# A Fourier vision tower whose last spectral layer is not turned back to pixels

### Which function is being tuned?

```python
for i in range(4):
    x1 = _fourier_layer(v, W1, W2)            # rfft2, 24x12 modes mixed over channels, irfft2
    x2 = jnp.einsum('bcxy,cd->bdxy', v, w_w[i]) + w_b[i][None, :, None, None]
    v = x1 + x2
    mean, var = jnp.mean(v, axis=(0, 2, 3), keepdims=True), jnp.var(v, axis=(0, 2, 3), keepdims=True)
    v = (v - mean) * jax.lax.rsqrt(var + BN_EPS) * bn_g[i] + bn_b[i]
    if i < 3:
        v = jax.nn.relu(v)
h = jnp.squeeze(jnp.einsum('bcxy,cu->bxyu', v, q_w) + q_b)
h = h + attention(_layernorm(h))
# router: top 2 of 64 experts, softmax gates
h = h + sum over e of gate[:, e] * (relu(xf @ W1[e] + b1[e]) @ W2[e] + b2[e])
```

### What was edited?

The last layer is no longer turned back to pixels before its norm. During the forward transform of the third layer, the Gram matrix of the pixels is summed on TensorE (`gram_of`). The mean and variance of the last layer come from this matrix and from sums over modes, before (`plain`) and after (`mixed`) mixing. The old pixels are multiplied by the last channel product and projection folded into one 32-row weight, and the modes, projected to one channel, are turned back alone (`xlow`, `tlow`) and added to the pixels read back. Pixels are sent to DRAM four images at a time, as they come. The weights of the first 64 slots are loaded as one block; the first product of an expert uses half of the rows, two experts in one tile, and ScalarE and VectorE share its bias and ReLU. The negation of weight rows is one ScalarE instruction over all partitions. The diff, cut:

```diff
 (TensorE, forward of the third layer)
+                def gram_of(j):
+                    for i in range(4):
+                        pe.wait_ge(vt_ready, (l * JN + j) * 4 + i + 1)
+                        for k in range(16):
+                            o, m = (i % 2) * 1024 + k * 64, slice((k % 2) * 64, (k % 2 + 1) * 64)
+                            w = vt[:, (2 * j + i // 2) % 3, o:o + 64]
+                            last = pe.matmul(PD[1][m, 0:64], w, w, start=(j == 0 and i == 0 and k < 2),
+                                             stop=(j == JN - 1 and i == 3 and k > 13))
...
                 for j in range(JN + 1):
                     if j < JN:
+                        if single:
+                            gram_of(j)
                         rows(j)
                     if j >= 1:
                         columns(j - 1)
...
 (TensorE, last layer)
-            mixing(LAYERS - 1)
-            inverse(LAYERS - 1, False)
-            norm(LAYERS - 1)
+            def plain(k):
...
+                for v in range(2):
+                    o = (k % 3) * 1024 + v * 512
+                    pe.matmul(banks[:, o:o + 384], cur[:, 0:128], spec[:, k, v * 12:v * 12 + 12, :], start=True,
+                              stop=True).then_inc(x_full, 1)
+            def mixed(k):
+                pe.wait_ge(x_taken, 2 * k + 2)
+                for v in range(2):
+                    o = (k % 3) * 1024 + v * 512
+                    pe.matmul(banks[:, o:o + 384], cur[:, 0:128], spec[:, k, v * 12:v * 12 + 12, :], start=True, stop=False)
+                pe.wait_ge(w_ready, (LAYERS - 1) * STEPS + k + 1)
+                w = wlast[k].rearrange("p (x n) -> p x n", x=KX)
+                for t in range(2):
+                    if t == 1:
+                        pe.wait_ge(m_turn, k + 1)
+                    for x_ in range(12):
+                        for h in range(2):
+                            r, v = slice(h * 64, (h + 1) * 64), (t + h) % 2
+                            o, kx = (k % 3) * 1024 + v * 512 + x_ * 32, v * 12 + x_
+                            last = pe.matmul(banks[r, o:o + 32], w[r, kx, :], spec[r, k, kx, :], start=False, stop=(x_ == 11))
+                    last.then_inc((m_turn, v_full)[t], 1)
+            for k in range(3):
+                plain(k)
...
+            mixed(0)
+            mixed(1)
+            plain(3)
+            mixed(2)
+            plain(4)
...
+            mixed(3)
+            plain(5)
+            mixed(4)
+            mixed(5)
...
+            pe.matmul(PD[1][:, 208:240], wlt, qs, start=True, stop=True).then_inc(p_full, 1)
 (the product of `qscaled` with the pixels is as before)
+            for k in range(6):
+                for j in range(JN):
+                    o = banks[:, j * 24 + k * 4:j * 24 + k * 4 + 4]
+                    pe.matmul(o, vlow[k][:, j * 128:(j + 1) * 128], qs[:, 0:4], start=True, stop=False)
+                    for q in range(QG):
+                        last = pe.matmul(o[q * 32:(q + 1) * 32], spec[:, k, :, j * 4 + q], minus_p, start=False, stop=True)
+            last.then_inc(p1_full, 1)
+            pe.wait_ge(p1_ready, 2)
+            for j in range(JN):
+                for r in range(2):
+                    for q in range(QG):
+                        m, o = slice(q * 32, (q + 1) * 32), (4 + q) * 512 + (j // 4) * 128
+                        last = pe.matmul(banks[(j % 4) * 32:(j % 4) * 32 + 12, o:o + 128], xlow[m, j, r, :],
+                                         txl[m, r * 128:(r + 1) * 128], start=(r == 0), stop=(r == 1))
+            last.then_inc(tl_full, 1)
+            pe.wait_ge(tl_ready, 1)
+            for h in range(2):
+                for x2 in range(2):
+                    for t in range(2):
+                        for q in range(QG):
+                            for i in range(4):
...
+                                last = pe.matmul(banks[q * 32:(q + 1) * 32, o:o + 64], w, tyl[r, t * 64:(t + 1) * 64],
+                                                 start=(t == 0), stop=(t == 1))
 (VectorE)
+            def plain_out(k):
...
+                    dve.bn_stats(sx[:, 2 * k + v, :], banks[:, o:o + 384]).then_inc(x_taken, 1)
+            def sum_out(k):
...
+                    dve.bn_stats(sv[:, 2 * k + v, :], banks[:, o:o + 384]).then_inc(v_taken, 1)
...
+            dve.wait_ge(low_full, 1)
+            step(dve.tensor_tensor(r4, r4, banks[:, 0:2048]..., ALU.add))
 (ScalarE)
-                    for h in range(2):
-                        w = wslot[i % 4][h * 64 + 32:h * 64 + 64].rearrange("p (m r o) -> p m r o", m=24, r=2)[:, :, 0, :]
-                        act.activation(w, w, ACT.Copy, scale=-1.0).then_inc(w_ready, 1)
+                    w = wslot[i % 4].rearrange("p (m r o) -> p m r o", m=24, r=2)[:, :, 0, :]
+                    act.activation(w, w, ACT.Copy, scale=bn[:, 14:15]).then_inc(w_ready, 1)
 (queue of SyncE)
+            sp.wait_ge(g_done, 1)
+            for i in range(2, STEPS):
+                sp.dma_start(wlast[i], fw[LAYERS - 1, i]).then_inc(wl_in[i - 2], 16)
...
-            sp.wait_ge(b_free, B0 + LAYERS * BL - BF + JN * 2 + 2)
-            for r in range(4):
-                sp.dma_start(pv[r], proj[r * 32:r * 32 + QG, :, :, :]).then_inc(pixels_sent, 16)
+            for j in range(JN):
+                sp.wait_ge(b_free, B0 + LAYERS * BL - BF + j * 2 + 4)
+                for r in range(4):
+                    sp.dma_start(pv[r][:, j], proj[r * 32:r * 32 + QG, j, :, :]).then_inc(pixels_sent[j // 4], 16)
...
+            sp.wait_ge(low_full, 1)
+            for n in range(4):
+                sp.dma_start(pool_[:, 9216 + n * 2048:11264 + n * 2048], w_first[:, n * 2048:(n + 1) * 2048]).then_inc(first_sent, 16)
...
+            for n in range(SLOT_TILES - EXPERTS):
...
+                sp.dma_start(w12[:, n, :], w_two[e, :, :].rearrange("e p n -> (e p) n")).then_inc(wd_in[n // 4], 16)
+                sp.dma_start(w1_all[EXPERTS // 2 + n // 2][r, :], w_one[e, :, :].rearrange("e p n -> (e p) n")).then_inc(wd_in[n // 4], 16)
 (TensorE, experts)
+            def turn(g):
...
+                for k in range(2):
+                    last = pe.transpose(PA[g % 2][:, k * 128:(k + 1) * 128], xg[:, g % 4, k * 128:(k + 1) * 128], ident[:, :])
+            def hidden(g):
...
                 for k in range(4):
+                    r, o = slice((k % 2) * 64, (k % 2 + 1) * 64), slice(k // 2 * 128, (k // 2 + 1) * 128)
+                    last = pe.matmul((PB, PD)[g % 2][k % 2][:, o], w1_all[2 * g + k // 2][r, :], xgt[r, g % 2, o], start=True,
+                                     stop=True)
```

More of the change, by code:

```diff
@@ L344, in weights @@
[L344 to L355, removed]
@@ L363, in _ @@
                                                           max_val=EXPERTS - 1)[1]
+            for n in range(SLOT_TILES - EXPERTS):
+                r, e = slice((n % 2) * 64, (n % 2 + 1) * 64), bass.ds(es[n], 1)
+                sp.dma_start(w12[:, n, :], w_two[e, :, :].rearrange("e p n -> (e p) n")).then_inc(wd_in[n // 4], 16)
+                sp.dma_start(w1_all[EXPERTS // 2 + n // 2][r, :], w_one[e, :, :].rearrange("e p n -> (e p) n")).then_inc(wd_in[n // 4], 16)
             sp.wait_ge(scattered, 32 * 16)
[L365 to L378, removed]
+            for g in range(GROUPS):
+                if g > 3:
+                    sp.wait_ge(xg_turned, g - 3)
+                tokens(g)
             sp.wait_ge(sum_ready, 2)
@@ L413, in _ @@
                                             xn[:, t * 64:(t + 1) * 64], None).then_inc(scattered, 16)
[L415 to L424, removed]
+            for g in range(GROUPS):
+                pool.wait_ge(yg_ready, g + 1)
+                pool.dma_start(slots_y[g * 512:(g + 1) * 512, :].rearrange("(k p) n -> p k n", k=4),
+                               yg[:, g % 4, :].rearrange("p (k n) -> p k n", k=4)).then_inc(yg_out[g % 4], 16)
+            for s in range(4):
+                pool.wait_ge(yg_out[s], GROUPS // 4 * 16)
             for t in range(TT):
@@ L433, in _ @@
         def _(act):
+            act.wait_ge(marks_set, 7)
             act.wait_ge(consts_in, NCONST)
@@ L518, in _ @@
             act.activation(gate[:, 16:32], gate[:, 0:16], ACT.Exp).then_inc(exp_ready, 1)
[L520 to L544, removed]
+            def turned(g):
+                act.wait_ge(xg_turned, g + 1)
+                if g > 1:
+                    act.wait_ge(hid_full, g - 1)
+                act.activation(xgt[:, g % 2, :], PA[g % 2][:, 0:256], ACT.Copy).then_inc(xgt_ready, 1)
@@ new lines, in units @@
+            def units(g):
+                act.wait_ge(hid_full, g + 1)
+                if g > 1:
+                    act.wait_ge(yg_full, g - 1)
+                for k in (0, 2):
+                    done = act.activation(hid[:, g % 2, k * 128:(k + 1) * 128], (PB, PD)[g % 2][0][:, k * 64:k * 64 + 128],
+                                          ACT.Relu, bias=b1_all[4 * g + k])
+                done.then_inc(hid_ready, 1)
```

(91 more changed lines are left out.)

342 lines of the change are left out of this document (245 added, 97 removed).

### Where does the old version spend its time?

One profiled execution on the slowest core, in us unless ns is written; L12 is line 12 of the kernel. 1 busy time (PEld: TensorE's weight loads), 2 busy tenths in 40 slices (PEclk: granted clock), 3 DMA queues, 4 the chain that ended last, 5 costly groups with the idle time before them and its releaser, 6 DMA issues.

```text
span 1156.5 us, 22158 instructions
## 1 busy us (share of the span) xinstructions
PE 795.2 (69%) x9913; PEld 470.9 (41%) x9914; DVE 621.9 (54%) x726; ACT 380.8 (33%) x504; POOL 90.6 (8%) x107
## 2 busy tenths in 40 slices
PE   5879994676899756679995666799960663019730
PEld 3546761114555411255552114455510562019730
DVE  1356657974666489556655894666521646501111
ACT  0313448601333493113336902233340301004300
POOL 1000000000000000000000000000001000552265
PEclk7557675787999978879997787899985655559965
DMA  7100001013000000310000003000003000018811
GB/s 256 57 9 9 6 3 55 1 56 112 1 1 2 1 1 1 111 57 1 2 1 1 1 1 112 1 2 1 1 14 90 1 1 0 17 43 235 221 31 37
DMA packets 43014, 44.89 MB, mean 39 GB/s; under 512 B 21757, under 2 KB 37546, under 8 KB 42666
## 3 DMA queue, kind: packets, MB, share of 16 engines
q1 hardware_dynamic: 39434, 35.11, 10.1%
q0 software_dynamic: 3488, 8.39, 2.3%
HBM read 35.10 MB, written 8.39 MB: 38 GB/s over the span
## 4 chain that ended last, share of the span: by engine, by line
PE 64%; DVE 18%; issue 5%; POOL 5%; DMA 4%; ACT 1%; SPq 1%; POOLq 0%; DVEq 0%
PE banks L1008 15%; PE banks L1028 14%; PE banks L927 6%; DVE pool L571 5%; PE banks L942 5%; PE banks L999 5%; PE banks L1017 3%; DVE pool L562 3%; POOL slots_x L412 3%; DVE pool L613 3%; POOL big L428 2%; PE banks L983 2%; PE banks L1173 2%; PE banks L966 2%; PE banks L1085 1%
## 5 line engine op out<-in xcount | busy, mean ns | idle before, releaser
L455 ACT ACTIVATE big<-banks,cur 128x512 f32<-128x512 f32 x256 | 161.4, 684 | 329.0 <-PE banks L1028 328.7
L619 DVE BATCH_NORM_STATS2 pool<-big 128x6 f32<-128x512 f32 x256 | 162.7, 678 | 170.2 <-ACT big L455 170.0
L1008 PE MATMUL banks<-big,cur 128*128 128x512 f32 x384 | 194.4, 630 | 0.0
L1028 PEld LDWEIGHTS banks<-tyx,pool 64*128 64x128 f32 x2048 | 141.6, 212 | 99.9 <-issue 69.2
L1028 PE MATMUL banks<-tyx,pool 64*128 64x128 f32 x2048 | 164.4, 310 | 12.6 <-DVE pool L613 12.6
L927 PE MATMUL banks<-pool,fyw 32*32 32x512 f32 x1536 | 83.2, 900 | 86.6 <-DVE pool L571 63.5
L613 DVE STREAM_TRANSPOSE pool<-banks 128x2048 f32<-128x2048 f32 x32 | 117.2, 3661 | 19.2 <-PE banks L999 19.2
L562 DVE STREAM_TRANSPOSE pool<-big 128x1024 f32<-128x1024 f32 x96 | 112.3, 1238 | 19.1 <-PE banks L927 13.7
L440 ACT ACTIVATE big<-big,bn 128x1024 f32<-128x1024 f32 x96 | 109.0, 1226 | 0.0
L1008 PEld LDWEIGHTS banks<-big,cur 128*128 128x128 f32 x384 | 67.0, 195 | 63.2 <-issue 54.7
L448 ACT ACTIVATE pool<-pool 32x768 f32<-32x768 f32 x48 | 40.3, 840 | 145.9 <-DMA pool<-in_L_tok_fw 145.0
(11 more groups left out here) (164 smaller groups left out, 688.2 us busy)
## 6 DMA issues: line engine op xcount, KB each, us to landing
pool<-in_L_tok_fw SPq DMA_DIRECT2D x24, 768.0 KB, 5.4
pool<-in_L_ffn_W SPq DMA_DIRECT2D x16, 384.0 KB, 4.1
slots_x<-big POOLq DMA_DIRECT2D x2, 1536.0 KB, 7.7
pool<-slots_x SPq DMA_DIRECT2D x24, 128.0 KB, 3.6
slots_y<-big POOLq DMA_DIRECT2D x24, 128.0 KB, 3.3
pool<-in_L_ffn_W SPq DMA_DIRECT2D x32, 96.0 KB, 2.6
pool<-in_x SPq DMA_DIRECT2D x64, 8.0 KB
big<-in_x SPq DMA_DIRECT2D x4, 128.0 KB, 3.1
```

The source lines that it names most:

```text
L455: act.activation(dst, P[c % 2].rearrange("p (h n) -> p h n", h=2), ACT.Identity, bias=cur[:, 128:129]).then_inc(free, 1)
L619: dve.bn_stats(stats[:, (2 * p + a) * NC + c, :], src).then_inc(stat_done, 1)
L1008: pe.matmul(P[c % 2][:, :], cur[:, 0:128], src, start=True, stop=False)
L1028: last = pe.matmul(o, zt[m, p % 2, c * 4 + k, :], tyx[m, :], start=False, stop=(k == 3))
```

### What were the times without the change?

| | |
|---|---|
| median of 3 runs | 1156.44 us (1150.08 to 1157.53) |
| profiled execution, its own time | 1158.15 us |
| its span, granted TensorE clock | 1156.5 us, 0.777 |
| TensorE matmul busy | 795.2 us (69%) |
| VectorE busy | 621.9 us (54%) |
| ScalarE busy | 380.8 us (33%) |
| GpSimd busy | 90.6 us (8%) |
| chain that ended last | PE 64%, DVE 18%, issue 5%, POOL 5%, DMA 4% |
| read from and written to HBM | 35.10 MB, 8.39 MB |

### What did the forecast say?

TensorE was taken as the bound around the change. From 1156 us: -135 for removed stretches, +35 Gram products, +47 last layer, +7 channel, -18 experts, -2 negation, giving 1090 us, between 1055 and 1130.

### What happened to the run time?

The kernel now needs 3.4% less time.

| | before | after |
|---|---|---|
| median, same chip, four runs each | 1156.99 us (1150.08 to 1158.91) | 1115.38 us (1114.02 to 1117.39) |
| ratio after to before | | 0.9656, 95% interval 0.9623 to 0.9689 |
| span of the profiled execution, clock | 1156.5 us, 0.777 | 1112.2 us, 0.742 |
| TensorE, VectorE, ScalarE busy | 795.2, 621.9, 380.8 us | 806.0, 585.1, 325.6 us |

The account below looks back on a forecast made before the run.

Parts of the forecast that it names:

- the stretch ahead of the change: Middle layers before the changed part: lighter weight negation was to give 2 us.
- the Gram products: Last forward transform: 512 added products at 0.11 us, 56 us, mostly filling 29 us of TensorE idle; net +35 us.
- the new last layer: After the transform: 24 products of 384 columns, 17 us, and 288 of 32 columns, 24 us; with gaps 47 us.
- the channel turned back: After the pixel product: about 430 small products, some 32 us, replace a wait of 26.5 us; net +7 us.
- the experts: Expert stage: preloaded weights and half-height products, 24 groups of about 2.1 us, 52 us instead of 70; net -18 us.
- the pixels would arrive underneath: After the pixel product: images sent singly arrive under the small products, replacing a wait that held a 16.13 us store.
- preloaded weights remove the stalls: Expert stage: TensorE, busy 58.4 of 70 us with weights moving at 199 GB/s, would no longer stall.

### Why was the prediction right, and where its terms were not?

**The main cause.** The kernel is faster because TensorE no longer turns the last layer back to pixels: the stretch from its mode mixing to the pixel product went from 141.1 us, in which TensorE was busy for 123.6, to 42.5 us. With the old expert stage put back, so that the rest of the change stood alone, the kernel took 1089.6 us against 1154.9 for the kernel before on that chip. The direction and the place were forecast.

**The sum was right only in part.** I forecast a gain of 66 us and 41.6 came. That the time still fell between 1055 and 1130 us is partly luck, since large errors of both signs stood against each other: by the two traces, the stretch ahead of the change, the Gram products and the new last layer came out 50 us better than forecast, and the channel turned back, the attention and the experts with the wait ahead of them 72 us worse. The new experts were to give 18 us and cost about 26: that one term is 44 us off.

**Gram products: forecast +35 us, measured +1.4.** Two steps were off. I priced a product at 0.11 us, 56 us in all, from attention products that all write the same output half. Here neighbours alternate between the two halves of the columns, and 64 of them took 3.88 us, 0.061 us each; with eight of one half and then eight of the other they took 6.36 us and the kernel 1136.6 us. The Trainium skill, "TensorEngine Tiling (Array Packing)", section Key Properties, says that different tiles can load weights and multiply in parallel; the trace agrees, though it does not show whether adding eight times in a row into the same sum has a part in the 6.36 us. The products filled 21 of the 29 us that TensorE idled in the transform before, just what my +35 took for granted. What I did not foresee is that the products beside them got faster: with hardly a wait left on TensorE the granted clock of the stretch went from 0.76 to 0.95, and the row products of the transform, whose code is the same, took 18.8 us in place of 28.4.

**The new last layer: forecast 47 us for its products, measured 37.** The products of 384 columns took 17.9 us (forecast 17), those of 32 columns 19.1 (forecast 24), and the gaps did not come. The norm steps behind them took 5.5 us; that they would be as long as the old ones, 6 us, was right.

**The channel turned back: forecast +7 us, measured +22.** I put some 430 small products, at 32 us, in the place of a wait of 26.5 us (a difference of 5.5 us, not 7). Those of four columns alone took 37 us, with the clock at 0.50 from 764 us on, and the remaining 192 products, with the steps of VectorE between them, took another 10; the 32 us were to cover all of it. Without nearly all products of four columns the kernel took 1079.6 us. That the pixels would arrive underneath was right, and earned nothing: without these products they were there 10.5 us after the pixel product, and with the stores held back to the last image the kernel took 1118.6 us, no measurable difference.

**The experts: forecast -18 us, measured +16.5 in the stage and +12.8 ahead of it.** Two steps failed. First, "preloaded weights remove the stalls" was right, TensorE had no stall left, but I took the clock of 0.93 that the old stage had for granted. The new stage ran all its 82.3 us at 0.50, and a group took 3.48 us where I had forecast 2.1. With the first products at full height, it took 51.1 us at 0.94; with half-height products and 24 dense products directly ahead, 46.7 us at 1.00, 1.91 us a group. So the forecast time of a group was met at the higher clock, but the half-height mix did not lift the clock by itself. It saves next to nothing either: at 1.00 a group with full-height products takes 1.95 us. In one version, entered at 1.00, a wait of 1.86 us for tokens was followed by 0.50 for the rest of the stage; the old stage, after a wait of 2.2 us, fell to 0.50 as well and was back at 1.00 within 4 us. The Trainium skill, "TensorE: Matmul & The Clock Gate", section What's actually happening, says that the throttled state is the default and that "activity releases the throttle". The runs agree that dense products release it, and differ for a reader who takes the busy column for that activity: 82.3 us counted as busy did not. What the chip counts, these runs do not show.

Second, I never priced the 64 loads of late weights, which stand in the queue of SyncE between the routing and the first tokens. At about 0.65 us to issue each they ended at 973 us, 12 us after the scatter had landed. With the tokens put ahead of the last 20 of them the kernel took 1102.1 us.

**Attention: forecast 0, measured +9.3 us.** Its instructions are the same, but transposes, keys and queries ran at 0.50 where the kernel before had 0.88. Leaving the small products out did not mend it (keys still 7.17 us, before 3.81), and dense products ahead of it held the higher clock only into the keys. In two versions with the small products spread over the steps of the pixel product, the keys took 3.81 us and the stretch up to the first scatter 101.7 us, the whole loss made good; a third, which runs the same instructions up to there, had the higher clock for part of the keys only (4.89 us). So the loss does not belong to the attention's code, and the same instructions do not get the same clock in every execution. What decides it stays open.

**Ahead of the change: forecast -2 us, measured -8.1.** Part of it lies in transforms whose code is the same, and runs of the kernel before spread by over 10 us, so I credit none of it to the simpler negation; it was not tried alone.

**What it comes to.** With full-height expert products that compute the reference, and tokens ahead of the last late weights, the kernel took 1071.6 us, 0.9293 (0.9262 to 0.9324) of the kernel before.

### What carries over to other kernels?

Price a TensorE stage at both clock levels before it is thinned out: here less work in the array ran at 0.50 where more work had 0.94, and a stage that only holds the higher level should be entered at it and kept from waiting. Work that fills the waits of TensorE can pay for itself in part: with the Gram products in its waits the transform went from a clock of 0.76 to 0.95. Alternate small products between column halves, since the same products cost 0.061 us that way and 0.10 us in runs of one half. Count what stands in a DMA queue between a late signal and the load that waits for it, even where no byte of it is needed yet.

### What I had not expected of the hardware

- Half-height products held a granted clock of 1.00 for 46.7 us but stayed at 0.50 for 82.3 us when entered at 0.50, counted as busy throughout in both.
- A wait of 1.86 us between groups of half-height products was followed, 1.6 us after it had ended, by a fall from 1.00 to 0.50 that lasted to the end of the stage. After a wait of 2.2 us the old full-height stage fell too and was back at 1.00 within 4 us.
- With products of four columns set between dense ones, the clock was 1.00 during the small ones and 0.50 during the dense ones, which took 3.17 us a step in place of 1.93.
- The attention's keys took 3.81 us in the kernel before, 7.17 us in the changed kernel, and 3.81 and 4.89 us in versions that left its instructions untouched.
- In a version that used it as a signal, a semaphore increment of GpSimd that stands behind 28 indirect DMAs in the program took effect at 932.5 us, when 16 of them had been started; it says nothing of how far the transfers are.
